# Part of VectorE's work in the stage of queries and keys is given to GpSimd

## The chip, the cores and the metric

The kernel runs on one core of one Trainium2 chip. The metric is the device time of one launch in microseconds (us); the median of the runs of the kernel before is 1575.12 us, the lowest 1573.73 and the highest 1575.20.

## What is computed

The input is a set of 3327 rows of 128 numbers (padded to 3328 = 26 blocks of 128) and a 3327x3327 adjacency matrix. A graph layer (graph convolution, three-headed graph attention, two gated recurrent cells) is added to the rows first. Then comes one transformer layer, and the change lies at its entry:

```python
x = x + gnn(layernorm(x), adj, adj, ...)
x = x + ffn(layernorm(x)[None], ...)[0]

def ffn(x, ...):                      # x: the layernormed rows, T = 3327, C = 128
    h = rmsnorm(x, ln1_w)
    q = (h @ wq.T) ...                # 4 heads of 32
    k = (h @ wk.T) ...                # 2 heads of 32
    v = (h @ wv.T) ...
    q = q * cos + rotate_half(q) * sin
    k = k * cos + rotate_half(k) * sin
    scores = q . k / sqrt(32), causal; att = softmax(scores); y = att @ v
    x = x + y @ wo.T
    ... top-2 of 8 experts, added to x
```

## The kernel before

The program is a row of blocks (each a `nc.Block()` in which every engine has its own list, with a meeting of all engines at its end): layernorm, graph products, graph attention, the recurrent cells, then `qkv_program` (the stage of queries and keys, lines 1338 to 1460), `attention_program` and `experts_program`. The 26 blocks of rows are handled in 7 chunks of 512 columns (`QCH`; the last has 256).

In `qkv_program` before the change:

- ScalarE and VectorE make two factors per row, `mean` (of the layernorm) and `var` (of layernorm and rmsnorm together). When `mean` is there, VectorE raises `s_ms`.
- VectorE (line 1390) makes `R` from `X`, which is the tensor `XR` in the profile: 26 scalings of 128x128, (x + nmean) * var, raising `s_r` per chunk. TensorE turns them (line 1181, in `transpose_all`), ScalarE copies the turned chunks to `HT` (line 1313).
- VectorE then clears the tile `zero` (line 1393), waits for the masks' load (`s_masks`), casts six 128x128 masks to bf16 (line 1396), and makes `XL`, the residual stream of the transformer layer, with 26 more scalings of 128x128 (line 1398).
- TensorE, after all its transposes, multiplies chunk c with four weights (lines 1451 to 1454) into four PSUM banks; there are two sets of banks, so chunk c waits from c = 2 on for the rotations of chunk c-2 (`s_slot`). An f32 matmul shows as two rows in the trace.
- VectorE, per chunk: waits for `s_cs` (the rope tables' load, once) and for the chunk's matmuls (`s_mm`), makes four products with cosine and sine (line 1414, tile `q_rot`, from PSUM), two sums (line 1418, tiles `Q` = `Q32` and `K` = `K32`), and then the second parts of the chunk before (line 1405, `residuals(c - 1)`): two differences, f32 value minus its bf16 rounding, stored as bf16 in `mid` (`partm` in the profile).
- ScalarE makes the bf16 roundings `hi` (`parth`, line 1435) when the sums are there, raising `s_hi`.
- TensorE, when the products of the sixth chunk are done (`s_slot` at 24), makes the values: 26 products of 64 columns (line 1457), which ScalarE copies out (line 1439).
- SyncE loads all inputs at the stage's start, waits until four differences are done (`s_part`), sends 18 copies of the first group of columns to the stacked operands `QA` and `KA` (line 1334), and waits for all 14 differences and for these copies.

GpSimd has no list in this stage. Its first instruction after it is the clearing of `t_nm` (line 1551) in the attention stage.

Of the kernel before, what the change touches and what calls it, by code (L numbers as in the profile page):

```python
# [7 lines left out]
NB = (N + P - 1) // P  # L8
NP = NB * P
# [11 lines left out]
BANK = 512  # L21
# [33 lines left out]
ALU = mybir.AluOpType  # L55
# [14 lines left out]
def chain(engine, sem):  # L70

    done = [0]

    def step(instruction):
        done[0] += 1
        instruction.then_inc(sem, 1)
        engine.wait_ge(sem, done[0])
    return step
# [1246 lines left out]
def stack_parts(sp, T, g):  # L1325


    hi, mid = T["parts"]
    cols = slice(GROUPS[g], GROUPS[g + 1])
    for i, (dst, heads, step, order) in enumerate((  # L1330
            (T["QA"], AH, HD, (hi, hi, mid)), (T["KA"], KV, HD * AH // KV, (hi, mid, hi)))):
        for h in range(heads):
            for j, part in enumerate(order):
                sp.dma_start(dst[HD * j:HD * (j + 1), h, cols],
                             part[step * h:step * h + HD, i, cols]).then_inc(T["s_stack"][g], 16)


def qkv_program(nc, t, T):


    X, XL, HT, V, Q32, K32 = (T[k] for k in ("X", "XL", "HT", "V", "Q32", "K32"))
    hi, mid = T["parts"]
    nk = len(QCH)
    KVD = KV * HD
    with ExitStack() as ctx:
        sem = lambda name: ctx.enter_context(nc.semaphore("q_" + name))
        tile = lambda name, shape, dt=F32: ctx.enter_context(nc.sbuf_tensor("q_" + name, shape, dt))
        ps = ctx.enter_context(nc.psum_tensor("q_ps", [P, 8, BANK], F32))
        r = T["R"]
        mean, var, ms = tile("mean", [P, NB]), T["spread"], tile("ms", [P, NB])  # L1350
        ln = tile("ln", [P, 1])
        wq, wqp, wk, wkp, wv = (tile(n, [P, m]) for n, m in (
            ("wq", C), ("wqp", C), ("wk", C), ("wkp", C), ("wv", KVD)))
        cs = tile("cs", [P, 2, NP])
        rot = tile("rot", [P, 2, 2, BANK])
        masks = tile("masks", [P, 6, P])
        s_in, s_cs, s_dve, s_rt, s_ms, s_rt2, s_r, s_tr, s_ht = map(
            sem, ("in", "cs", "dve", "rt", "ms", "rt2", "r", "tr", "ht"))
        s_v, s_mm, s_slot, s_add, s_hi, s_part, s_masks = map(
            sem, ("v", "mm", "slot", "add", "hi", "part", "masks"))  # L1360
        NIN = 6
        NV = (NB + 7) // 8
        block = ctx.enter_context(nc.Block())

        @block.sync
        def _(sp):
            for dst, name in ((ln, "ln1"), (wq, "wqT"), (wqp, "wqpT"), (wk, "wkT"), (wkp, "wkpT"), (wv, "wvT")):
                sp.dma_start(dst[:], t[name]).then_inc(s_in, 16)
            sp.dma_start(cs[:], t["rope"]).then_inc(s_cs, 16)
            sp.dma_start(masks[:], t["masks"].rearrange("p (k c) -> p k c", k=6)).then_inc(s_masks, 16)  # L1370
            sp.wait_ge(s_part, 2 * GROUPS[1] // BANK)
            stack_parts(sp, T, 0)
            sp.wait_ge(s_part, 2 * nk)
            sp.wait_ge(T["s_stack"][0], 16 * STACK_DMAS)

        @block.vector
        def _(v):
            step = chain(v, s_dve)
            v.wait_ge(s_rt, 1)
            step(v.reciprocal(mean[:], ms[:]))  # L1380

            step(v.tensor_tensor(ms[:], var, mean[:], ALU.mult))
            step(v.tensor_tensor(ms[:], ms[:], mean[:], ALU.mult))
            v.sem_inc(s_ms, 1)
            v.wait_ge(s_rt2, 1)
            step(v.reciprocal(var, ms[:]))
            step(v.tensor_tensor(var, var, mean[:], ALU.mult))
            for b0, nb in QCH:
                for b in range(b0, b0 + nb):
                    m = v.tensor_scalar(r[:, b, :], X[:, b, :], T["nmean"][:, b:b + 1], var[:, b:b + 1],  # L1390
                                        ALU.add, ALU.mult)
                m.then_inc(s_r, 1)
            v.memset(T["zero"][:], 0.0)
            v.wait_ge(s_masks, 16)
            for i, name in enumerate(("cmask", "cmaskT", "eyeb", "two", "tri", "oneb")):
                v.tensor_copy(T[name][:], masks[:, i, :])
            for b in range(NB):
                m = v.tensor_scalar(XL[:, b, :], X[:, b, :], T["nmean"][:, b:b + 1], mean[:, b:b + 1],
                                    ALU.add, ALU.mult)

            def residuals(c):
                cols = slice(c * BANK, min((c + 1) * BANK, NP))
                for i, full in enumerate((Q32, K32)):
                    v.wait_ge(s_hi, 2 * c + i + 1)
                    v.tensor_tensor(mid[:, i, cols], full[:, cols], hi[:, i, cols], ALU.subtract).then_inc(s_part, 1)

            v.wait_ge(s_cs, 16)
            for c, (b0, nb) in enumerate(QCH):
                w, base = nb * P, 4 * (c % 2)
                cols = slice(c * BANK, c * BANK + w)  # L1410
                v.wait_ge(s_mm, c + 1)
                for i in range(2):
                    for j in range(2):
                        v.tensor_tensor(rot[:, i, j, 0:w], ps[:, base + 2 * i + j, 0:w], cs[:, j, cols],
                                        ALU.mult).then_inc(s_slot, 1)
                for i, full in enumerate((Q32, K32)):
                    v.wait_ge(s_slot, 4 * c + 2 * i + 2)
                    v.tensor_tensor(full[:, cols], rot[:, i, 0, 0:w], rot[:, i, 1, 0:w], ALU.add).then_inc(s_add, 1)
                v.wait_ge(s_add, 2 * c + 2)
                if c:  # L1420
                    residuals(c - 1)
            residuals(nk - 1)

        @block.scalar
        def _(a):
            a.activation(ms[:], var, ACT.Sqrt, bias=T["eps"][:, 0:1], scale=1.0 / C).then_inc(s_rt, 1)
            a.wait_ge(s_ms, 1)
            a.activation(ms[:], ms[:], ACT.Sqrt, bias=T["eps"][:, 1:2], scale=1.0 / C).then_inc(s_rt2, 1)
            a.wait_ge(s_in, 16 * NIN)
            turned_to(a, s_tr, s_ht, ps[:, 4:6, :], HT, ln[:])  # L1430
            for c, (b0, nb) in enumerate(QCH):
                cols = slice(c * BANK, c * BANK + nb * P)
                for i, full in enumerate((Q32, K32)):
                    a.wait_ge(s_add, 2 * c + i + 1)
                    a.copy(hi[:, i, cols], full[:, cols]).then_inc(s_hi, 1)
            for k in range(NV):
                nb = min(8, NB - 8 * k)
                a.wait_ge(s_v, k + 1)
                a.copy(V[:, 8 * k:8 * k + nb, :], ps[:, 4 + k, 0:nb * KVD].rearrange("p (b d) -> p b d", b=nb))

        @block.tensor
        def _(pe):
            transpose_all(pe, ps[:, 4:6, :], r, T["eye"][:], s_tr, s_ht, s_src=s_r)
            pe.wait_ge(s_in, 16 * NIN)
            for c, (b0, nb) in enumerate(QCH):
                w, base = nb * P, 4 * (c % 2)
                h = HT[:, b0 * P:b0 * P + w]
                pe.wait_ge(s_ht, 1 if c == 0 else nk)
                if c >= 2:
                    pe.wait_ge(s_slot, 4 * (c - 1))  # L1450
                pe.matmul(ps[:, base, 0:w], wq[:], h, start=True, stop=True)
                pe.matmul(ps[:, base + 1, 0:w], wqp[:], h, start=True, stop=True)
                pe.matmul(ps[:, base + 2, 0:w], wk[:], h, start=True, stop=True)
                pe.matmul(ps[:, base + 3, 0:w], wkp[:], h, start=True, stop=True).then_inc(s_mm, 1)
            pe.wait_ge(s_slot, 4 * (nk - 1))
            for b in range(NB):
                m = pe.matmul(ps[:, 4 + b // 8, (b % 8) * KVD:(b % 8 + 1) * KVD],
                              HT[:, b * P:(b + 1) * P], wv[:], start=True, stop=True)
                if b % 8 == 7 or b == NB - 1:
                    m.then_inc(s_v, 1)  # L1460
# [944 lines left out]
```

## Time and profile before

| | us |
|---|---|
| median of the runs | 1575.12 |
| profiled execution, whole | 1577.10 |
| profiled execution, span from first to last instruction | 1575.3 |
| VectorE busy in the span | 1065.2 (68%) |
| TensorE busy in the span | 1410.0 (90%) |
| GpSimd busy in the span | 101.2 (6%) |
| stage of queries and keys | about 850.5 to 910.6 |

Times in the rows are us from the start of the span. Busy shares are of matmuls that overlap, so a busy TensorE is not one at its peak. PEclk is the granted clock of TensorE: 1.00 stands for 2.4 GHz and 0.50 for 1.2 GHz. A wait "<- X" names what ended the idle time before an instruction.

### The profile page before, as it was taken

To read this page: it belongs to the slowest core of one execution; us is meant where nothing else is said; L and a number is where in the kernel's file an instruction comes from. 1 tells how busy PE (TensorE), PEld (TensorE's weight loads), DVE (VectorE), ACT (ScalarE), POOL (GpSimd) and SP (SyncE) were. 2 spreads that over 40 slices of the span, in tenths; PEclk is the share of its full clock that TensorE was granted. 3 is DMA by queue.
4 is the path that set the end of the run, shared out by engine and by line. 5 is a ranking of instruction groups with operands and counts; after the bars stand their busy time and mean duration, and the time that the engine had idled before them with its cause. 6 is when DMAs were issued, how large, how long until landed. Compare 5 with 4: busy or idle time off the path is not lost. (4 is left out here: it accounts for less than half of the span.)

```text
span 1575.3 us, 23212 instructions
## 1 busy us (share of the span) xinstructions
PE 1410.0 (90%) x9610; PEld 711.8 (45%) x9610; DVE 1065.2 (68%) x1525; ACT 658.0 (42%) x582; POOL 101.2 (6%) x109
## 2 busy tenths in 40 slices
PE   4899999699999999999895687898999999799992
PEld 4344448344444444444343333332333333477771
DVE  5565754788888888886376958778776765135653
ACT  3000001777677767775355212343434534443330
POOL 0000000000000000000000000000000003600366
PEclk9899999799999999999896859999999999999996
DMA  5577641422232232210102144000000002112233
GB/s 167 181 255 229 217 153 46 178 87 87 100 116 87 87 113 104 87 44 0 46 0 105 31 122 133 2 2 1 2 2 2 1 1 61 58 42 59 75 84 102
DMA packets 58588, 128.70 MB, mean 82 GB/s; under 512 B 6853, under 2 KB 43757, under 8 KB 54765
## 3 DMA queue, kind: packets, MB, share of 16 engines
q1 hardware_dynamic: 55149, 120.31, 23.2%
q0 software_dynamic: 3328, 6.82, 1.5%
q8 instruction: 80, 1.31, 0.3%
q14 instruction: 31, 0.25, 0.0%
HBM read 109.52 MB, written 13.76 MB: 78 GB/s over the span
## 5 line engine op out<-in xcount | busy, mean ns | idle before, releaser
L746 PE MATMUL m_G<-room,m_hw 128*128 128x512 f32 (+1 forms) x1092 | 442.4, 565 | 6.4 <-DVE room L688 6.4
L746 PEld LDWEIGHTS m_G<-room,m_hw 128*128 128x128 f32 x1092 | 208.5, 191 | 242.2 <-issue 225.6
L1739 DVE TENSOR_REDUCE t_pm<-t_M 128x1 f32<-128x512 f32 (+3 forms) x392 | 232.5, 631 | 99.9 <-PE t_M L1571 63.4
L1696 ACT ACTIVATE t_pt<-t_S 128x2048 f32<-128x2048 f32 (+1 forms) x98 | 166.5, 1699 | 271.1 <-PE t_S L1628 175.6
L1571 PE MATMUL t_M<-KA,QA 96*32 96x512 bf16 (+3 forms) x1568 | 139.4, 378 | 29.5 <-DVE t_pm L1739 24.5
L424 PE MATMUL a_ps<-a_at,H 128*128 128x512 f32 (+1 forms) x364 | 158.2, 587 | 1.6 <-ACT NS L413 0.9
L688 DVE TENSOR_TENSOR room<-room 128x3328 f32<-128x3328 f32 x42 | 150.8, 3619 | 7.0 <-ACT room L716 4.4
L682 DVE TENSOR_SCALAR room<-NM,Ecol 128x3328 f32<-128x3328 f32 x52 | 101.6, 1953 | 64.4 <-PE m_G L746 64.0
L1571 PEld LDWEIGHTS t_M<-KA,QA 96*32 96x32 bf16 x1568 | 39.0, 96 | 167.8 <-DVE t_pm L1739 144.1
L718 ACT ACTIVATE room<-room 128x3328 f32<-128x3328 f32 x26 | 77.4, 2977 | 80.6 <-DVE room L682 80.6
L1620 PE MATMUL t_S<-Q,K 32*128 32x512 f32 (+3 forms) x880 | 105.9, 561 | 2.2 <-ACT t_pt L1696 1.2
L424 PEld LDWEIGHTS a_ps<-a_at,H 128*128 128x128 f32 x364 | 69.2, 196 | 85.1 <-issue 82.7
L1648 PE MATMUL t_O<-t_pt,V 128*32 128x512 f32 (+3 forms) x880 | 95.9, 521 | 0.6 <-ACT t_rec L1689 0.5
L1656 PE MATMUL t_D<-t_pt,ones 128*32 128x512 f32 (+3 forms) x880 | 93.8, 511 | 0.0
L721 ACT ACTIVATE room<-NM,EcolN 128x3328 f32<-128x3328 f32 x26 | 80.0, 3077 | 15.1 <-PE m_G L746 15.1
L716 ACT ACTIVATE room<-room 128x3328 f32<-128x3328 f32 x26 | 77.4, 2977 | 20.5 <-DVE room L682 20.5
L1842 POOL DMA_INDIRECT xtable<-R,x_slot x52 | 50.5, 971 | 524.0 <-DVE x_slot L1936 508.8
L724 ACT ACTIVATE room<-room 128x3328 f32<-128x3328 f32 x26 | 77.4, 2979 | 0.8
L338 DVE TENSOR_SCALAR room<-a_at 128x1792 fp8e4<-128x1792 f32 (+1 forms) x52 | 53.4, 1026 | 33.4 <-DMA a_at<-in_adjT 32.4
L2045 DVE TENSOR_TENSOR e_hh<-e_sg,e_ps 128x341 f32<-128x341 f32 x66 | 33.7, 510 | 60.7 <-ACT e_sg L2112 51.1
L413 ACT COPY NS<-a_ps 128x512 f32<-128x512 f32 (+1 forms) x7 | 3.4, 567 | 169.9 <-PEq L486 111.8
L2112 ACT ACTIVATE e_sg<-e_ps 128x341 f32<-128x341 f32 x66 | 30.1, 457 | 89.9 <-PE e_ps L2182 89.8
(301 smaller groups left out, 1741.0 us busy)
## 6 DMA issues: line engine op xcount, KB each, us to landing
a_at<-in_adjT SPq DMA_DIRECT2D x26, 896.0 KB, 4.8
room<-in_adjT SPq DMA_DIRECT2D x14, 1664.0 KB, 6.7
a_at<-in_adjT SPq DMA_DIRECT2D x26, 768.0 KB, 4.4
XR<-in_adjT SPq DMA_DIRECT2D x6, 1664.0 KB, 7.0
H<-in_adjT SPq DMA_DIRECT2D x6, 1664.0 KB, 6.9
e_xt<-xtable SPq DMA_DIRECT2D x15, 256.0 KB, 3.1
ytable<-e_y SPq DMA_DIRECT2D x15, 256.0 KB, 2.4
q_cs<-in_rope SPq DMA_DIRECT2D x1, 3328.0 KB, 11.0
```

The costliest lines, as they stand in the source:

```text
L424: m = pe.matmul(ps[:, a:a + w], H[:, b.row, :], at[:, b.slot, a:a + w], start=b.start, stop=False, skip_group_check=True)
L682: v.tensor_scalar(ys[n % NY], NM[:, h, :], Ecol[:, b * EROWS + h:b * EROWS + h + 1], 0.0, ALU.add, ALU.min).then_inc(s_z, 1)
L688: v.tensor_tensor(ys[n % NY], ys[n % NY], slots[b % NA], ALU.mult).then_inc(s_w, 1)
L716: a.activation(ys[n % NY], ys[n % NY], ACT.Exp).then_inc(s_y, 1)
L721: a.activation(ys[(n + 2) % NY], NM[:, 2, :], ACT.Relu, scale=-1.0, bias=EcolN[:, b * EROWS + 2:b * EROWS + 3]).then_inc(s_relu, 1)
L746: m = pe.matmul(G[:, k, 0:w], hw[:, b % 2, h * C:(h + 1) * C], ys[n % NY][:, c0:c0 + w], start=(n == 0), stop=(n == HEADS * NB - 1), skip_ ...
L1571: m = pe.matmul(bank[r:r + HD, 0:w], QA[0:STACK, h, q + r:q + r + HD], KA[0:STACK, h // REP, kc * BANK:kc * BANK + w], start=True, stop=no ...
L1620: pe.matmul(S[:, h, j * w + col:(j + 1) * w], K32[r, kb * P:(kb + 1) * P], Q32[r, q0 + col:q0 + w], start=j == 0, stop=False, skip_group_c ...
L1648: pe.matmul(O[r, col:w], V[:, kb, g:g + HD], pt[:, n % 2, h, j * w + col:(j + 1) * w], start=n == first[c], stop=False, skip_group_check=T ...
L1656: m = pe.matmul(D[HD * h:HD * (h + 1), col:w], T["ones"][:, 0:HD], pt[:, n % 2, h, j * w + col:(j + 1) * w], start=n == first[c], stop=Fal ...
L1696: a.activation(pt[:, n % 2, :, col:w], S[:, :, col:w], ACT.Exp, scale=float(HD) ** -0.5).then_inc(s_e, 1)
L1739: v.tensor_reduce(pm[:, kc, h, s:s + 1], bank[:, 0:w], AX, ALU.max).then_inc(s_mr, 1)
```

## The change

GpSimd gets a list in this stage. The clearing of `zero`, the 26 scalings to `XL`, the six casts and the 14 differences leave VectorE's list and go to GpSimd's, with `XL` first (after `s_ms`), then the casts (after the masks' load), then the differences in the order of the chunks, each after its own rounding (`s_hi`). VectorE keeps the factors, `R`, the products with cosine and sine and the sums.

```diff
+        @block.gpsimd
+        def _(g):
+            g.memset(T["zero"][:], 0.0)
+            g.wait_ge(s_ms, 1)
+            for b in range(NB):
+                g.tensor_scalar(XL[:, b, :], X[:, b, :], T["nmean"][:, b:b + 1], mean[:, b:b + 1],
+                                ALU.add, ALU.mult)
+            g.wait_ge(s_masks, 16)
+            for i, name in enumerate(("cmask", "cmaskT", "eyeb", "two", "tri", "oneb")):
+                g.tensor_copy(T[name][:], masks[:, i, :])
+            for c in range(nk):
+                cols = slice(c * BANK, min((c + 1) * BANK, NP))
+                for i, full in enumerate((Q32, K32)):
+                    g.wait_ge(s_hi, 2 * c + i + 1)
+                    g.tensor_tensor(mid[:, i, cols], full[:, cols], hi[:, i, cols], ALU.subtract).then_inc(s_part, 1)
+
         @block.vector
...
-            v.memset(T["zero"][:], 0.0)
-            v.wait_ge(s_masks, 16)
-            for i, name in enumerate(("cmask", "cmaskT", "eyeb", "two", "tri", "oneb")):
-                v.tensor_copy(T[name][:], masks[:, i, :])
-            for b in range(NB):
-                m = v.tensor_scalar(XL[:, b, :], X[:, b, :], T["nmean"][:, b:b + 1], mean[:, b:b + 1],
-                                    ALU.add, ALU.mult)
-
-            def residuals(c):
-                cols = slice(c * BANK, min((c + 1) * BANK, NP))
-                for i, full in enumerate((Q32, K32)):
-                    v.wait_ge(s_hi, 2 * c + i + 1)
-                    v.tensor_tensor(mid[:, i, cols], full[:, cols], hi[:, i, cols], ALU.subtract).then_inc(s_part, 1)
...
                 v.wait_ge(s_add, 2 * c + 2)
-                if c:
-                    residuals(c - 1)
-            residuals(nk - 1)
```

## Rows read from the trace of the kernel before

**Rows 1.** Busy time by stretch of the stage (the first line names the columns).

```profile
core 0: us, PE busy (x) PEld busy (x) DVE busy (x) ACT busy (x) POOL busy (x), PEclk, DMA share, GB/s
...
861.40:865.96 4.56, 4.56 (x15) 2.22 (x14) 0.16 (x3) 1.05 (x2) 0.00 (x0) 1.00 0.66 279
865.96:873.43 7.47, 2.88 (x7) 0.95 (x5) 7.47 (x32) 0.00 (x0) 0.00 (x0) 0.95 0.00 0
...
899.39:910.60 11.21, 10.84 (x52) 10.65 (x52) 6.41 (x14) 3.89 (x8) 0.00 (x0) 0.53 0.01 3
910.60:941.00 30.40, 24.57 (x268) 7.45 (x268) 19.29 (x37) 4.61 (x3) 0.95 (x1) 0.50 0.48 118
```

**Rows 2.** Timeline of VectorE: start, length, engine, line, tiles, count, idle before.

```profile
854.66 6.76 DVE L1390 TENSOR_SCALAR R<-XR,nmean,spread 128x128 f32<-128x128 f32 x26
...
865.96 0.23 DVE L1396 CAST cmask<-q_masks 128x128 bf16<-128x128 f32 x1 [4.40 <-DMA q_masks<-in_masks]
...
866.77 6.75 DVE L1398 TENSOR_SCALAR XL<-XR,nmean,q_mean 128x128 f32<-128x128 f32 x26
873.43 2.49 DVE L1414 TENSOR_TENSOR q_rot<-q_ps,q_cs 128x512 f32<-128x512 f32 x4
...
877.15 2.48 DVE L1414 TENSOR_TENSOR q_rot<-q_ps,q_cs 128x512 f32<-128x512 f32 x4
...
880.87 0.69 DVE L1405 TENSOR_TENSOR partm<-Q,parth 128x512 bf16<-128x512 f32 x1
...
882.09 2.48 DVE L1414 TENSOR_TENSOR q_rot<-q_ps,q_cs 128x512 f32<-128x512 f32 x4
...
896.86 2.48 DVE L1414 TENSOR_TENSOR q_rot<-q_ps,q_cs 128x512 f32<-128x512 f32 x4
```

**Rows 3.** Timeline of TensorE in the stage.

```profile
855.83 3.81 PE L1181 MATMUL q_ps<-eye,R 128*128 128x128 f32 x16 [9.75 <-DVE R L1390]
...
861.81 1.02 PE L1451 MATMUL q_ps<-HT,q_wq 128*128 128x512 f32 x2
...
864.39 1.02 PE L1454 MATMUL q_ps<-HT,q_wkp 128*128 128x512 f32 x2
...
876.06 2.05 PE L1451 MATMUL q_ps<-HT,q_wq 128*128 128x512 f32 x2 [7.22 <-DVE q_rot L1414]
...
879.57 1.02 PE L1453 MATMUL q_ps<-HT,q_wk 128*128 128x512 f32 x2
...
899.39 10.84 PE L1457 MATMUL q_ps<-q_wv,HT 128*128 128x64 f32 x52 [2.87 <-DVE q_rot L1414]
```

**Rows 4.** Timeline of ScalarE, its last copy in the stage.

```profile
910.27 0.27 ACT L1439 COPY V<-q_ps 128x128 f32<-128x128 f32 x1 [0.27 <-PE q_ps L1457]
```

**Rows 5.** DMA issues of the stage: tile, queue, count, KB, us to landing.

```profile
q_cs<-in_rope SPq DMA_DIRECT2D x1, 3328.0 KB, 11.0
```

**Rows 6.** GpSimd's groups by line and shape: busy us, mean ns, idle before.

```profile
L2014 POOL DMA_INDIRECT K<-ytable,x_slot x26 | 24.7, 950 | 7.9 <-issue 7.9
L1551 POOL MEMSET t_nm<- 128x1024 bf16 x1 | 1.0, 951 | 910.3 <-POOLq L1345 910.3
...
L2396 POOL MEMSET const-float32-1.0<- 128x1 f32 x1 | 0.1, 104 | 0.0
```

**Rows 7.** Timeline of all engines, where GpSimd and VectorE run side by side.

```profile
1556.93 1.05 POOL L2014 DMA_INDIRECT Q<-ytable,x_slot  x1 [0.30 <-issue]
1557.08 0.35 DVE L2034 SCALAR_TENSOR_TENSOR XR<-Q,x_share,XR 128x128 f32<-128x128 f32 x1
...
1571.66 0.35 DVE L2034 SCALAR_TENSOR_TENSOR XR<-Q,x_share,XR 128x128 f32<-128x128 f32 x1 [3.11 <-DMA K<-ytable,x_slot]
```

**Rows 8.** Timeline of SyncE's queue: the rope load, first and last stacking copy.

```profile
853.99 0.43 SPq L1369 DMA_DIRECT2D q_cs<-in_rope  x1
...
887.12 1.27 SPq L1334 DMA_DIRECT2D QA<-parth  x2
...
897.93 0.59 SPq L1334 DMA_DIRECT2D KA<-parth  x1
```

## The prediction

> **What bounds the kernel now.** The chain that the page follows back from the last instruction covers only the last 35 us, in the experts' stage, so the stage of queries and keys has to be read by itself: first the busy time by stretch [rows 1], then the timelines of VectorE and TensorE beside each other [rows 2, 3]. Every stage ends in a meeting of all engines, so what this stage loses or gains, the whole kernel does. In [rows 1] TensorE runs until about 868.8 and then stands until 876.06, while VectorE is busy without a gap from 865.96 on. TensorE's wait of 7.22 us ends with VectorE's first product [rows 3]: VectorE had first waited 4.40 us for the masks, cast them, and made the 26 scalings to `XL` in 6.75 us, though the first chunk's matmuls were ready at 865.41 [rows 2, 3]. From then on VectorE sets the pace: a chunk takes 877.15 - 873.43 = 3.72 us without differences and 882.09 - 877.15 = 4.94 us with them, so a pair of differences costs 1.22 us [rows 2]. The sixth chunk's products start at 896.86; 2.53 us later the values' matmuls start on TensorE, take 10.84 us, and a last copy of ScalarE ends the stage [rows 2 to 4]. So the chain is: scalings to `R`, transposes, first chunk's matmuls, VectorE's wait, casts and `XL`, five periods of VectorE, the values. VectorE's own work after the sixth chunk and GpSimd lie beside the values' 10.84 us.
>
> **What the change takes off this chain.** *The start.* VectorE's first product now waits for the matmuls (865.41) and the rope tables (853.99 + 11.0 = 864.99) [rows 3, 5, 8] and can start at about 865.5 in place of 873.43: 7.9 us. The wait for the masks goes to GpSimd's list, where only the casts and the differences stand behind it; the masks are there at 865.96 [rows 2]. *The pace.* Between the products of the first and the sixth chunk lie five periods, four of them with differences: 896.86 - 873.43 = 23.43 us become 5 x 3.72 = 18.6, another 4.8 us. TensorE needs about 8 x 0.43 = 3.44 us for a chunk at full clock [rows 3], under 3.72, so it doesn't become the bound. The pairs of the last chunks lay beside the values and give nothing. Together 12.7 us, if nothing else moves.
>
> **What it adds.** *GpSimd's prices.* The trace of before has no elementwise GpSimd instruction with an input. Its clearing of 128x1024 takes 951 ns and one of 128x1 about 104 [rows 6], so 0.83 ns an element and 0.1 us fixed. That gives a lower end of 0.21 us for 128x128 and 0.53 for 128x512; the upper end is the pitch of its DMA instructions, 0.95 + 0.30 = 1.25 us [rows 6]. I stay near the elementwise row and count a read as half as much again: 0.27 us for a scaling or cast (one read), 1.2 us for a difference (two reads). The list is then 26 x 0.27 + 6 x 0.27 + 12 x 1.2 + 2 x 0.65 = 24.3 us, in a stage that has 57 us from the time at which `mean` is there. The Trainium skill, GPSIMD Engine Reference, section "Performance versus the Vector engine", gives 4497 ns for an f32 `tensor_tensor` of 2048 elements; as an estimate that would be 1.12 us for 512, and the list 23 us.
>
> *`R` beside `XL`.* GpSimd starts `XL` when `mean` is there, just before VectorE starts `R` (854.66 to 861.4), and `R` is on the chain. Whether the two hinder each other no row shows for such a pair. The lower end is no stretch: the only place where both work side by side on tiles has VectorE at 0.35 us with and without GpSimd beside it, and GpSimd at 1.05 in place of 0.95 [rows 6, 7], so they do touch, and GpSimd yields. The upper end is that VectorE waits out every one of GpSimd's scalings: 26 x 0.27 = 7.0 us. I take the middle, 3.5 us, as those rows are of GpSimd instructions that move few operands. *The clock.* TensorE's clock is at full when the first chunk's matmuls run [rows 1], right after the dense transposes [rows 3]; with `R` stretched these thin out, and the first chunk's matmuls would begin at 1.2 GHz, as the third chunk's did after the wait: its four matmuls from 876.06 to 879.57 took 3.51 us where four take 1.72 at full clock [rows 3]. That is 1.8 us (ends: 0 where the clock has risen, 3.4 where all eight run slow). *The sums beside the differences.* Two differences (2.4 us) about fit beside the four products (2.48) of the next chunk, and a little may reach into the sums; I take 0.15 us in each of five periods, 0.8 us (ends: 0, and a whole difference each time, 6.0).
>
> **Cover.** SyncE's copies start after the second chunk's differences; from the first issue to the last are 10.8 us [rows 8], and they would start at about 881 and land by about 895, nine us before the stage ends. GpSimd's last differences would end at about 900, four us before the end. If that cover went, each us of GpSimd beyond it would lengthen the stage. The clearing of `zero` and the casts are wanted only in the next stage and cost nothing. The values' length of 10.84 us, nearly all at half clock, and the next stage's 30 us at half clock [rows 1] I leave as they are, though the clock's steps may fall elsewhere.
>
> **The sum.** 12.7 - 3.5 - 1.8 - 0.8 = 6.6 us. The profiled execution's span of 1575.3 becomes 1568.7 (whole: 1577.1 to 1570.5); from the median of 1575.12 it is 1568.5 us.
>
> **The rivals.** *No hindrance.* VectorE's `R` keeps 6.76 us, the clock rises as before, and the whole 12.7 us come: 1562.4. For it speak VectorE's even 0.35 us in [rows 7]; against it that these are other instructions.
>
> *GpSimd holds VectorE up* (the slower end). If each scaling of `R` waits out one of `XL`, and these cost more than I took, the stretch eats the gain: it decides at 26 x t = 12.7 - 1.8 - 0.8, t = 0.39 us a scaling. At 0.6 us, between 0.27 and the 1.25 of GpSimd's DMA instructions [rows 6], the stretch is 15.6 us and the time 1575.1 + 15.6 + 2.6 - 12.7 = 1580.6. For it speaks that `R` and `XL` start together and VectorE must do 26 instructions in turn with 26 others; against it that GpSimd's simple row is cheap. The Trainium skill, SBUF — State Buffer, section "Who interferes with whom", states this rule: VectorE and GpSimd share a pair of ports, a VectorE scaling that uses both ports takes it for a whole instruction, and the second to come is fully blocked. By that rule the time lies between my forecast and this rival; no row of before shows it.
>
> *The differences hold the sums.* If sums and differences exclude each other and a difference costs 2.0 us, a period is 3.72 - 2.4 + 4.0 = 5.3 us in place of 3.72, some 8 us over five periods; with 3.5 and 1.8 for the start, 12.7 - 8 - 5.3 leaves -0.6: 1575.7. A difference over 1.2 is possible, 2.0 lies beyond every row of GpSimd.
>
> **Chances.** Forecast (turns are taken, gain 1.5 to 9 us) 0.40; no hindrance 0.33; GpSimd holds `R` up 0.17; differences hold the sums 0.10. A measurement of this kernel can tell some 0.2%, 3.2 us. Of the forecast 0.30 lies above that and 0.10 within; no hindrance is all faster; of the third 0.14 is slower and 0.03 within; of the fourth 0.06 within, 0.03 slower, 0.01 faster. That makes faster 0.64, same 0.19, slower 0.17. The range goes from 1561 (no hindrance and a us from the clock in the values) to 1577, which leaves out the worse half of the third case; the forecast's own is 1566 to 1573.6.
>
> **What would show it.** In the profile after: GpSimd's rows for line `XL` (0.27 us or so, pitch against `R`); the length of the 26 scalings to `R` (about 10.3 us in place of 6.76; 6.8 for no hindrance; over 16 for the third case); VectorE's first product at about 870.8 (865.5; over 877) and the step from product to product (3.7 to 3.9, or over 5); the clock during the first eight matmuls; the values starting about 6.6 us sooner than 899.39, and the stage ending with them and not with GpSimd's last difference. The forecast is wrong if `R` isn't stretched, or stretched by over 9 us, or if GpSimd's list ends last.

## The result, and the profile after

The changed kernel takes 1561.82 us (1561.58 to 1563.53) where the kernel before takes 1574.61 in the same series: a ratio of 0.9911 (95% interval 0.9895 to 0.9926), 12.8 us less. In a later series, beside the last variants below, it was 1561.76 against 1574.72, ratio 0.9916 (0.9898 to 0.9934). The forecast was 6.6 us less. The time is that of its rival "no hindrance" (12.7 us), but not quite by that rival's way: `R` was held up a little, and shorter values made up for it.

The timeline of VectorE after, with the rows that answer to [rows 2]:

```profile
852.72 7.71 DVE L1406 TENSOR_SCALAR R<-XR,nmean,spread 128x128 f32<-128x128 f32 x26
864.89 2.48 DVE L1417 TENSOR_TENSOR q_rot<-q_ps,q_cs 128x512 f32<-128x512 f32 x4 [4.46 <-PE q_ps L1454]
...
868.61 2.48 DVE L1417 TENSOR_TENSOR q_rot<-q_ps,q_cs 128x512 f32<-128x512 f32 x4
871.01 0.68 DVE L1421 TENSOR_TENSOR Q<-q_rot 128x512 f32<-128x512 f32 x1
...
883.48 2.48 DVE L1417 TENSOR_TENSOR q_rot<-q_ps,q_cs 128x512 f32<-128x512 f32 x4
...
888.54 1.31 DVE L1421 TENSOR_TENSOR Q<-q_rot 128x256 f32<-128x256 f32 x1
```

VectorE now waits for TensorE ahead of its first product, not the other way round. The step from product to product is 868.61 - 864.89 = 3.72 us and stays so: the sixth comes 18.59 us after the first, where it took 23.43. The sums keep their 0.68 us, all but one. `R` grew by 0.95 us, to 7.71.

TensorE's timeline after (for [rows 3]), and GpSimd's new one:

```profile
861.17 1.02 PE L1451 MATMUL q_ps<-HT,q_wq 128*128 128x512 f32 x2
...
886.02 9.70 PE L1457 MATMUL q_ps<-q_wv,HT 128*128 128x64 f32 x52 [1.66 <-DVE q_rot L1417]
896.32 0.30 PE L1571 MATMUL t_M<-KA,QA 96*32 96x128 bf16 x4 [0.60 <-PEq L1345]
```

```profile
851.77 11.98 POOL L1381 TENSOR_SCALAR XL<-XR,nmean,q_mean 128x128 f32<-128x128 f32 x26 [2.37 <-DVEq L1400]
863.96 0.29 POOL L1385 CAST cmask<-q_masks 128x128 bf16<-128x128 f32 x1 [0.21 <-DMA q_masks<-in_masks]
...
868.70 1.16 POOL L1390 TENSOR_TENSOR partm<-Q,parth 128x512 bf16<-128x512 f32 x1 [3.27 <-ACT parth L1435]
869.82 1.16 POOL L1390 TENSOR_TENSOR partm<-K,parth 128x512 bf16<-128x512 f32 x1
872.42 1.16 POOL L1390 TENSOR_TENSOR partm<-Q,parth 128x512 bf16<-128x512 f32 x1 [1.43 <-ACT parth L1435]
...
888.41 1.16 POOL L1390 TENSOR_TENSOR partm<-K,parth 128x512 bf16<-128x512 f32 x1
```

GpSimd idles 3.27 us ahead of its first difference and 1.43 ahead of each pair. A pair runs from 868.70 to 870.98, and the next sum starts at 871.01: they just miss each other. The one exception is in the half chunk: the sum at 888.54 meets the difference at 888.41, ends 0.28 us after that has ended (889.57), and takes 1.31 us in place of 0.42. That lies beside the values and costs nothing.

The stage of before ends with the first matmul of the attention stage, in TensorE's timeline of before:

```profile
910.83 0.30 PE L1571 MATMUL t_M<-KA,QA 96*32 96x128 bf16 x4 [0.60 <-PEq L1345]
```

The pieces in us; the start of `R` is the zero for the first product and the attention stage, so that what went differently ahead of the stage stays out:

| | before | after | after, later series |
|---|---|---|---|
| length of `R` | 6.76 | 7.71 | 7.02 |
| first product | 18.77 | 12.17 | 11.48 |
| first to sixth product | 23.43 | 18.59 | 18.60 |
| sixth product to values | 2.53 | 2.54 | 2.54 |
| values | 10.84 | 9.70 | 9.37 |
| start of the attention stage's matmuls | 56.17 | 43.60 | 42.59 |
| from there to the end | 664.5 | 663.3 | 668.1 |

So the stage is 12.6 us shorter: 6.6 at the start, 4.8 by the pace, 1.1 in the values. The two profiled spans differ by 1575.3 - 1559.6 = 15.7; 1.9 of that lies ahead of the stage and 1.2 behind it, where the program is the same. (The profiled execution of before, 1577.1, was itself 2.5 us over the median of 1574.61.)

### The profile page after: what moved, and what is told of

Read it like the earlier page. It is cut to its first block and busy times, and to the rows that moved or that the text cites. A ratio compares the mean times of both kernels' runs of the same rounds, so it can differ in the third digit from the quotient of the medians.

```text
span 1559.6 us, 23214 instructions
## 1 busy us (share of the span) xinstructions
PE 1403.9 (90%) x9610; PEld 708.6 (45%) x9610; DVE 1051.1 (67%) x1478; ACT 658.2 (42%) x582; POOL 130.7 (8%) x156
```

## The experiments

The diffs are against the changed kernel, and shortened.

**The start alone.** The differences go back to VectorE.

```diff
-            for c in range(nk): ...   # the differences in GpSimd's list
+            def residuals(c): ...     # in VectorE's list, as before
...
+                if c:
+                    residuals(c - 1)
+            residuals(nk - 1)
```

> The clearing, the casts and the scalings to XL go to GpSimd, the differences stay with VectorE. Theory (the terms add up, each on its own piece of the chain): from the start of R to the first product the same 12.2 us as in the changed kernel (18.8 before), the step from product to product the old 4.94 us, the values' matmuls 2.5 us after the sixth chunk's products; the stage about 6.5 us shorter than before, some 1568 us in all. Rival (the early start is worth nothing without the faster pace, since TensorE then waits for the banks all the same): the values start as late as before, and the whole stays within 2 us of 1574.6.

Measured 1569.61 us against 1575.79, ratio 0.9951 (0.9932 to 0.997). VectorE's timeline of this kernel:

```profile
854.42 7.53 DVE L1401 TENSOR_SCALAR R<-XR,nmean,spread 128x128 f32<-128x128 f32 x26
866.42 2.48 DVE L1418 TENSOR_TENSOR q_rot<-q_ps,q_cs 128x512 f32<-128x512 f32 x4 [4.46 <-PE q_ps L1458]
...
875.07 2.48 DVE L1418 TENSOR_TENSOR q_rot<-q_ps,q_cs 128x512 f32<-128x512 f32 x4
...
879.99 2.47 DVE L1418 TENSOR_TENSOR q_rot<-q_ps,q_cs 128x512 f32<-128x512 f32 x4
```

The first product comes 12.0 us after the start of `R`, and the step is 4.92 again. The stage, up to the attention stage's matmuls, is 56.17 - 49.49 = 6.7 us shorter: the early start keeps its worth without the faster pace.

**The differences alone.**

```diff
-            g.memset(...); g.wait_ge(s_ms, 1); XL ...; casts ...
+            v.memset(...); casts ...; XL ...      # in VectorE's list, as before
```

> Only the 14 differences go to GpSimd; clearing, casts and XL stay with VectorE. Theory (the terms add up): first product as late as before, 18.8 us after the start of R, then 3.72 us from product to product; the stage 4.8 us shorter, some 1569.8 us in all, or 1.1 less if the values keep the full clock longer, as in the changed kernel. R back at 6.76 us, since GpSimd has nothing to read then. Rival: the differences only seemed free because XL's earlier end left GpSimd time: the step would lie over 4.0 us.

Measured 1573.02 us against 1575.79, ratio 0.9989 (0.9974 to 1.0005): in the whole time this part alone can't be told from no change. The trace tells it. VectorE's timeline of this kernel:

```profile
854.57 6.76 DVE L1398 TENSOR_SCALAR R<-XR,nmean,spread 128x128 f32<-128x128 f32 x26
...
873.20 2.47 DVE L1417 TENSOR_TENSOR q_rot<-q_ps,q_cs 128x512 f32<-128x512 f32 x4
...
881.44 2.48 DVE L1417 TENSOR_TENSOR q_rot<-q_ps,q_cs 128x512 f32<-128x512 f32 x4 [0.86 <-PE q_ps L1454]
```

`R` is back at 6.76 us. The step is 3.72 but for one of 4.54, in which VectorE waits 0.86 us for matmuls that ran at half clock after TensorE's long wait. The stage is 5.0 us shorter. 6.7 + 5.0 is 11.7, of 12.6: in the stage the parts add up, but for about that 0.86. In the whole time they give 6.2 and 2.8 us, 9.0 of 12.8; the intervals are too wide to say whether anything is missing there.

**`XL` only after `R`.**

```diff
+            g.wait_ge(s_r, nk)
             g.wait_ge(s_ms, 1)
             for b in range(NB):
```

> The changed kernel with one wait more: GpSimd starts XL only when all 26 scalings to R are done. Theory (R and XL take turns at a port): R falls from 7.71 to 6.76 us, XL keeps 0.43 us a scaling throughout in place of 0.43 to 0.52, the first product comes 0.9 us sooner; GpSimd's list then starts its differences some 4 us late, at about 12 us behind the first product, catches up, and on the way holds up a sum or two by up to 1.1 us each, so the gain over the changed kernel is 0.9 us at most and may turn to a loss of 1. Rival (R is slow for another reason, such as loads into the memory at that time): R stays at 7.7 us.

Measured 1567.81 us against 1575.79, ratio 0.9941 (0.992 to 0.9963): less gained than by the change as it is (0.9911 and 0.9916; the intervals just overlap), and the stage takes 45.27 us in place of 43.60. VectorE's and GpSimd's timelines of this kernel:

```profile
868.19 0.83 DVE L1422 TENSOR_TENSOR Q<-q_rot 128x512 f32<-128x512 f32 x1
868.94 0.68 DVE L1422 TENSOR_TENSOR K<-q_rot 128x512 f32<-128x512 f32 x1
869.65 2.48 DVE L1418 TENSOR_TENSOR q_rot<-q_ps,q_cs 128x512 f32<-128x512 f32 x4
872.06 5.08 DVE L1422 TENSOR_TENSOR Q<-q_rot 128x512 f32<-128x512 f32 x1
877.07 0.68 DVE L1422 TENSOR_TENSOR K<-q_rot 128x512 f32<-128x512 f32 x1
```

```profile
871.85 0.29 POOL L1386 CAST oneb<-q_masks 128x128 bf16<-128x128 f32 x1
872.11 1.15 POOL L1391 TENSOR_TENSOR partm<-Q,parth 128x512 bf16<-128x512 f32 x1
...
875.44 1.15 POOL L1391 TENSOR_TENSOR partm<-K,parth 128x512 bf16<-128x512 f32 x1
877.87 1.15 POOL L1391 TENSOR_TENSOR partm<-Q,parth 128x512 bf16<-128x512 f32 x1 [1.28 <-ACT parth L1436]
```

`R` fell to 6.75 us, as the theory of turns has it; the loads, the rival, ran beside `R` here too (DMA share 0.99, as before the change). But GpSimd was late, and stood with four differences back to back when the sum at 872.06 came. That sum ended at 877.14, 0.55 us after the fourth difference. I had expected 1.1 us at most: one difference, not four. TensorE waited 4.45 us for the products behind it and then ran at half clock, so VectorE waited another 1.59 us ahead of the sixth chunk's products. From the first to the sixth product it took 24.70 us in place of 18.59. Two scalings to `XL` that met pairs of sums took 1.50 and 1.39 us, so the hold-up goes both ways. The products, with one input in PSUM, keep 2.48 us for four whatever GpSimd does. The Trainium skill, SBUF — State Buffer, section "Who interferes with whom", says as much: a VectorE instruction with two inputs in SBUF contends with a GpSimd instruction that reads SBUF, one with a single SBUF input outside the two-port modes doesn't. These traces agree, with 5.08 us for a sum and 2.48 for four products.

**Long instructions beside `R`.** Extra work that nobody reads, ahead of `XL`:

```diff
+            for k in range(8):
+                if k >= 2:
+                    g.wait_ge(s_scr, k - 1)
+                g.tensor_scalar(scr[:, k % 2, :], X[:, 4 * (k % 4):4 * (k % 4) + 4, :].rearrange("p b c -> p (b c)"),
+                                T["nmean"][:, 0:1], mean[:, 0:1], ALU.add, ALU.mult).then_inc(s_scr, 1)
             for b in range(NB):
```

> The changed kernel with eight scalings of 128x512 into a scratch tile ahead of XL on GpSimd, so that R meets long instructions in place of short ones; these eight are extra work that nobody reads. Theory A (the second to come is blocked for the whole instruction, one for one): R's scalings come at the pitch of the long ones, 1.2 us or more, as long as these last, and R takes 14 us or more. Theory B (GpSimd yields, as in the later part of R in the changed kernel): R stays under 9 us and the long scalings are stretched in its place. In both cases GpSimd's list ends later by some 10 us, and its differences come late; if they exclude the sums, sums of 0.68 us grow by up to 1.1 us.

A single run: 1574.31 us. VectorE's `R`, then TensorE:

```profile
854.42 13.26 DVE L1413 TENSOR_SCALAR R<-XR,nmean,spread 128x128 f32<-128x128 f32 x26
```

```profile
863.70 1.09 PE L1181 MATMUL q_ps<-eye,R 128*128 128x128 f32 x4 [0.64 <-DVE R L1413]
...
868.45 1.91 PE L1458 MATMUL q_ps<-HT,q_wq 128*128 128x512 f32 x2
870.16 1.92 PE L1459 MATMUL q_ps<-HT,q_wqp 128*128 128x512 f32 x2
871.87 1.27 PE L1460 MATMUL q_ps<-HT,q_wk 128*128 128x512 f32 x2
872.97 1.02 PE L1461 MATMUL q_ps<-HT,q_wkp 128*128 128x512 f32 x2
```

Theory A holds, one for one: seven scalings to `R` come at the long ones' pitch (the time from start to start) of 0.75 us, where 1.2 or more was expected and so 14 us or more for `R`, and then eighteen at `XL`'s 0.43. `R` is 6.5 us longer than alone, the transposes thin out, the clock is still at 1.2 GHz when the first matmuls begin, and the first chunk takes 1.9 us more. That is the forecast's chain (stretch, then clock) in a kernel where the stretch is there, with the clock at the size it was given (1.8). The differences still run in the gaps, and all steps are 3.72 us.

**`XL` from the fifth scaling on, the casts last; and `XL` in the gaps.**

```diff
 # first variant                       # second variant
+ g.wait_ge(s_r, 1) ahead of XL        2 scalings to XL, g.wait_ge(s_r, nk), 14 more,
  XL, differences, then the casts      differences, the last 10; the casts at the end of VectorE's list
```

> GpSimd starts XL when the first four scalings to R are done, and makes the casts after the differences in place of before. Theory (who is there first keeps its pace): R takes 6.8 us, XL 0.51 us a scaling until R ends and 0.43 after, XL ends some 13 us after R's start, just before the first sums, the differences run as in the changed kernel; the stage is 0.9 us shorter than in the changed kernel. Rival (one for one from any start): R 8 us or more, nothing gained. If XL or the differences of the first chunk run into the sums, sums of 0.68 us grow to 1 or more.

> GpSimd makes 2 scalings to XL ahead of R, 14 between R's end and the first sums, and 10 after the last differences; VectorE makes the six casts at its list's end, beside the values. So GpSimd reads nothing while VectorE scales R or makes sums, but for the products' stretches. Theory (the two exclude each other only on instructions that need the shared port, products from PSUM don't): R at 6.8 to 7.2 us, all sums at 0.68 but the last chunk's, the first product 0.6 to 0.9 us sooner than in the changed kernel, and the stage still ends with the values and not with GpSimd: 42.7 us from R's start to the attention stage in place of 43.6, where the values take as long. Rival: the last scalings end after the values, and the stage is longer by up to 2 us.

In the later series (the changed kernel: 1561.76 us) the first took 1562.17 and the second 1560.70, against 1574.72 before; the intervals of all three overlap. In the first, `R` still took 7.45 us, now with two scalings to `R` for one to `XL` and both slowed (0.29 and 0.58 us apart): the theory that who is there first keeps its pace falls. TensorE's timeline of this kernel:

```profile
850.82 7.36 PE L1181 MATMUL q_ps<-eye,R 128*128 128x128 f32 x26 [9.75 <-DVE R L1407]
857.97 1.91 PE L1452 MATMUL q_ps<-HT,q_wq 128*128 128x512 f32 x2
859.68 1.47 PE L1453 MATMUL q_ps<-HT,q_wqp 128*128 128x512 f32 x2
...
884.12 6.02 PE L1458 MATMUL q_ps<-q_wv,HT 128*128 128x64 f32 x52 [1.67 <-DVE q_rot L1418]
891.53 0.30 PE L1572 MATMUL t_M<-KA,QA 96*32 96x128 bf16 x4 [1.39 <-PEq L1345]
```

The first matmuls ran at half clock although `R` was shorter than in the first profile of the changed kernel, and the first product came 1.2 us later; the values ran at full clock, and the stage took 41.88 us, the shortest of all.

In the second, `R` is back at its length alone, and all sums but the half chunk's stay at 0.68; VectorE's timeline:

```profile
849.55 6.75 DVE L1410 TENSOR_SCALAR R<-XR,nmean,spread 128x128 f32<-128x128 f32 x26
860.90 2.48 DVE L1421 TENSOR_TENSOR q_rot<-q_ps,q_cs 128x512 f32<-128x512 f32 x4 [4.60 <-PE q_ps L1461]
```

The first product comes 0.8 us sooner than in the first profile of the changed kernel and 0.1 sooner than in the second; the stage takes 42.92 us (43.60 and 42.59 in the changed kernel). So what the contention still costs at the start of the changed kernel is under a us. In both variants GpSimd's list ended last, 0.70 and 0.55 us after ScalarE's last copy of the values, and held the attention stage back by that. In the whole time neither order can be told from the change as it is; other orders were not tried.

**Each difference twice.** Once more into a scratch tile that nobody reads:

```diff
                     g.wait_ge(s_hi, 2 * c + i + 1)
+                    if c:
+                        g.wait_ge(s_scr, 2 * c + i - 1)
+                    g.tensor_tensor(scr[:, i, 0:min(BANK, NP - c * BANK)], full[:, cols], hi[:, i, cols],
+                                    ALU.subtract).then_inc(s_scr, 1)
```

> Each difference is made twice on GpSimd, once into a scratch tile that nobody reads, so GpSimd needs 4 x 1.12 = 4.5 us a chunk where VectorE needs 3.72. Theory (the sums are held up as long as GpSimd's next instruction stands ready, seen as one sum of 5.08 us): the sums grow to 2 us and more, the step from product to product goes to 5 to 6 us, and the values start 8 us or more later than in the changed kernel: the third rival of the prediction at its price. Rival (GpSimd's list is merely longer and the sums slip in between): the step stays at 3.7 to 4.0 us, GpSimd's list ends last, and the stage ends some 3 us later.

A single run: 1577.54 us. VectorE's timeline:

```profile
875.88 2.48 DVE L1423 TENSOR_TENSOR q_rot<-q_ps,q_cs 128x512 f32<-128x512 f32 x4
878.29 1.35 DVE L1427 TENSOR_TENSOR Q<-q_rot 128x512 f32<-128x512 f32 x1
879.56 1.64 DVE L1427 TENSOR_TENSOR K<-q_rot 128x512 f32<-128x512 f32 x1
881.23 2.48 DVE L1423 TENSOR_TENSOR q_rot<-q_ps,q_cs 128x512 f32<-128x512 f32 x4
```

From the third product on the step is 5.35 us (the one ahead of it 5.64), and the stage 51.22: the whole gain of the pace and more is gone. The prediction's fourth case (a step of 5.3 us, 1575.7) exists, with twice the differences that the change brings. Here the sums took turns with single differences and weren't held for four; a difference that met a sum took 1.57 us from start to start in place of 1.12, so these two nearly add up (1.12 and 0.60).

## Why the prediction was right or wrong

The chain through the stage and its gain of 12.7 us before any hindrance were right: the start is worth 7.9 us less what `R` and the transposes give back (0.95 and 0.35), which is the 6.6 measured; the pace gave 4.8 of 4.8. The cover held: the last difference ended at 891.66, the stage at 896.

GpSimd's prices, from start to start: a difference took 1.12 us (1.2 taken; the estimate from the Trainium skill, GPSIMD Engine Reference, section "Performance versus the Vector engine", was 1.12, and the trace agrees), a cast 0.24 (0.27). A scaling took 0.43 alone, not 0.27, more than the 0.39 at which the third case was to decide. The two prices did not come out of one rule: a read counted as half as much again gives 0.32 for a scaling where it gives 1.2 for a difference.

**The step that failed** is "I take the middle, 3.5 us" for `R` beside `XL`: it cost 0.95 us. With it went the 1.8 us of the clock that hung on it, and the 0.8 us for the sums were nothing on the chain either. Its upper end was built wrongly: it added GpSimd's whole scaling to each of VectorE's. Taken one for one, a scaling to `R` comes at GpSimd's pitch and not after it, so the cost is 0.43 - 0.26 = 0.17 us each, 4.5 us for all 26, and the third case would have decided at 0.26 + 0.39 = 0.65 us a scaling, not at 0.39. And one for one is what happened only at first. The stretches of the changed kernel, by the instructions of `R` and then of `XL` (busy time and count by stretch):

```profile
core 0: us, PE busy (x) PEld busy (x) DVE busy (x) POOL busy (x), PEclk, DMA share, GB/s
852.72:855.21 2.49, 0.71 (x4) 0.72 (x4) 2.49 (x6) 0.00 (x0) 0.50 1.07 319
855.21:860.43 5.22, 4.97 (x20) 3.27 (x20) 5.21 (x21) 0.00 (x0) 0.50 0.98 420
```

```profile
core 0: us, DVE busy (x) POOL busy (x), PEclk, DMA share, GB/s
852.72:855.21 2.49, 0.00 (x0) 2.49 (x7) 0.50 1.07 319
855.21:860.43 5.22, 0.00 (x0) 5.22 (x12) 0.50 0.98 420
```

In the first stretch VectorE makes six scalings to `R` (DVE, x6), after the first one 0.43 us apart, GpSimd's pitch; in the second the other twenty run at their own 0.26, and `XL` falls to 0.51, two of `R` for one of `XL`. So `R` lost about 6 x 0.17 = 1.0 us. In the profile of the later series it lost 0.26 us.

The first matmuls ran at full clock (861.17, 1.02 us for two), behind transposes that stayed nearly dense. That was close: the granted clock rose 0.6 us ahead of them, and 0.2 us ahead in the profile of the later series. In the variant with `XL` from the fifth scaling on, `R` took 7.45 us, the transposes had no gap, and the clock rose 2.6 us after the first matmuls had begun. So a stretched `R` can go with a late clock, as beside the long instructions, but in this variant the clock was late with less of a stretch than in the changed kernel; what else decides it stays open.

The rest is the values: left at 10.84 us, they took 9.70, because the full clock was granted for their first 1.85 us and not for 0.6 (mean 0.60 of full over the values, 0.53 in [rows 1]). The prediction had this only as the end of its range, "a us from the clock in the values". Why the clock stayed is not shown. TensorE had stood 1.66 us ahead of the values and not 2.87, but with the same 1.66 or 1.67 us they took from 9.23 to 10.46 us in five profiles and 6.02 in a sixth.

So 6.6 foreseen, plus 2.55 of stretch (3.5 less 0.95), 1.8 of clock, 0.8 of sums and 1.1 of values, less 0.35 in the transposes, is 12.5, which is the stage's 12.6 but for rounding. That the time came out at the 12.7 us of no hindrance is luck: the 1.3 us that the start gave back and the 1.1 that the values gained nearly cancel.

## What to carry to other kernels

Where VectorE and GpSimd hinder each other, price each pairing by turns: here the scalings to `R` came at worst at the pitch of `XL` (0.43 us) and not at the sum of both (0.69), while sums and differences of 512 columns nearly added up (1.57 us a turn), and one sum waited for four differences. Only some instructions count (here scalings within SBUF and sums of two SBUF tiles, not products from PSUM). What made this offload nearly free is that the helper was never late: started early it idled ahead of every pair and ran in the gaps, while the same list started 8 us later held one sum for four of its instructions. A gain on a chain is worth checking for what the clock does to the work behind it, in both directions.

## What the runs showed of the hardware

- Who gives way between VectorE and GpSimd isn't fixed. `R` beside `XL` ran one for one for six scalings and then two for one in the first profile of the changed kernel, two for one nearly throughout in the second, and one for one to the end after the long instructions; sums met differences one for one in one kernel and were held for four in another. What settles it was not found.
- GpSimd's scaling takes 0.43 us for 128x128 and 0.75 for 128x512: 0.32 us fixed and 0.84 ns an element, about the price per element of its clearing [rows 6]. The fixed part is three quarters of a small one.
- The values took 6.02 us where the clock stayed at 2.4 GHz for all of them (`XL` only after `R`, and `XL` from the fifth scaling on), against 9.23 to 11.36 in the other profiles. The work behind them, up to the end, is the same program, but it took 668 to 669 us in four profiles and 663 to 666 in six. TensorE was granted 1.2 GHz for 85 to 92 us of it in the four and for 73 to 82 in the six. Both kernels with values of 6.02 are among the four, but so are one with 9.37 and one with 11.36. So the clock's steps behind the stage go with some 5 us of the whole, more than several of the terms argued over here.
